# Values held, weights streamed on four column groups, and half of the exponentials straight from PSUM

## The chip, the cores and the metric

The program runs on all 8 cores of one Trainium2 chip (two dies of four cores). Each core computes its own 256 of the 2,048 output rows and stores them. The metric is the time of the slowest core in device microseconds. Engines: PE (TensorE: matmuls, and PEld its weight loads), DVE (VectorE), ACT (ScalarE), POOL (GpSimd), SP (SyncE, it only issues DMAs here). PE writes PSUM, eight banks of 512 f32 columns on 128 partitions; DVE and ACT read it, POOL doesn't.

## The reference, cut to what matters

`x` is 4 batches x 512 tokens x 128, `ctx` 4 x 77 x 128. Two layers follow each other. The change is in the first attention of layer 0:

```python
qm = split_heads(q @ Wq.T + bq)      # 16 heads of 8; q = layernorm(x)
km = split_heads(k @ Wk.T + bk)      # 77 keys from ctx
vm = split_heads(v @ Wv.T + bv)
scores = einsum('bnlh,bnph->bnlp', qm, km) / sqrt(8)
p = softmax(where(mask, scores, -1e8))
x1 = x + merge_heads(einsum('bnlp,bnph->bnlh', p, vm)) @ Wo.T + bo
```

Behind it come a self-attention over the 4 batches at each position (4 heads of 32), a mixture of 8 experts with a capacity of 256 tokens each (so each core has to know the gate of all tokens, and computes the first attention for all 16 blocks of 128), a second cross-attention that keeps the 32 largest of 77 scores per head, and a feed-forward part with a shift by one token. These are for the core's own rows only, and aren't changed.

## The kernel before, in words

The program is written by hand for each engine. A list of 796 steps, `ORDER`, says in which order each engine issues its steps: `walk` runs through it and each engine takes those whose names it has. So the order of the work on one engine is that of the list, and an engine that waits keeps waiting whatever stands behind it. Semaphores tie the engines together; `hold` leaves out a wait that an earlier one implies; `bank_free` lets a PE step wait until the readers of all earlier users of its PSUM bank are done, by the table `BANKS`.

Banks: `psS` four banks (one for each group of 4 heads; Sa is groups 0 and 1, Sb is 2 and 3), `T0` and `T1` for turns, `M0` and `M1` for products.

A unit u is one of 4 blocks x 4 batches; block j has units 4j to 4j+3. For a unit the steps are, with their engine and line:

- `sa`, `sb` (PE, L1106): scores of groups 0, 1 and of groups 2, 3. The queries of a group lie on 32 partitions and are the weights, the keys (4 heads x 77, each head's keys zero outside its 8 partitions) are streamed: 308 columns, K = 32.
- `mx` twice (DVE, L711): maxima of 8 heads each; `subA`, `subB` (DVE, L716, L723): scores less their maximum, from PSUM into `s0`, 616 columns each.
- `exp` (ACT, L481): one exponential of all 1232 columns with the scale 1/sqrt(8), into `e0`.
- `ta`, `tb`, `tc` (PE, L1117): ten turns of 128-column chunks of `e0`, across head borders, into T0, T1, T0; `ca`, `cb`, `cc` (ACT, L487, L492, L497, L498): copies into `pT`.
- `v` (PE, L1129): ten matmuls into M0. The weights (`pT`, 128 x 128, tokens as columns) are loaded, the values are streamed: `vblk0` has for each chunk the 27 columns of 3 heads (8 values and a one for the denominator), three times over, so 81 columns.
- `nm` (DVE, L738, L741): reciprocal of the 16 denominators, product with the 128 values into `at0`.

For a block: layernorm of the next block (`hstats`, `hroot`, `hshift`, `hnorm` L456, `hturn`, `hT`), queries (`hq`, `hqT`), and behind four units `ot` (PE: turns of `at0`), `aT` (ACT, L503: copy into `at0T`, with the bias bv), `op` (PE: projection, L1143), `xadd`, `zstats`, `znorm` (ACT, L463), `zturn`, and the self-attention (`qkva`, `qkvb`, `qs`, `qk` on POOL, `red`, `soft`, `mexp`, `softw`, `wv`, `total`, `mturn`, `proj`, `res`), then the gate. The list mixes this work of block j with the units of block j+1 and j+2. `fill` steps are PE matmuls without use that go to a bank in idle time.

Once for all: `vm` (PE) makes the values of all batches, `vkeep` (DVE, L663) masks them into `vsrc`, `vs0` to `vs2` (PE, L1048) spread them over the chunks' rows, `vmask` (DVE, L671) keeps of each row only its own head's. `wmix`, `kblk`, `kblk1s` (DVE) prepare weights and keys.

Behind nm@15 follow for the last block: op@3, xadd@3, zstats@3, znorm@3, qkva and qkvb of units 12 to 15, the self-attention and the gate, `places`, `cap`, the second layer's top-k (`tk`, DVE, L917 and L919) and the end.

## Time and profile before

| | before |
|---|---|
| median of 3 runs | 244.1 us (244.03 to 245.14) |
| profiled execution | 244.67 us, its slowest core's span 242.9 us |
| spans of the 8 cores | 239.5 to 242.9 us, mean granted clock 0.958 to 0.972 |
| PE, DVE busy | 198.3, 202.2 us (82%, 83%) |
| ACT, POOL busy | 90.4, 88.9 us (37%, 37%) |
| instructions of PE, DVE, ACT, POOL | 1266, 783, 200, 108 |

The profiled execution lies 1.8 us above its span (the start and end of the program) and 0.6 us above the median. Busy time is the time in which at least one instruction of the engine runs. A record is one instruction in the trace; an f32 matmul has two records, an f32 turn (a transpose by PE) one. The granted clock is a share of TensorE's full 2.4 GHz, so 0.50 is 1.2 GHz.

### The profile page before, as it was taken

The numbers are of one execution on the slowest core, as the hardware profiler recorded it, in microseconds if no ns is written. First come the engines' busy times: TensorE is split into PE (matmuls) and PEld (weight loads), VectorE is DVE, ScalarE is ACT, GpSimd is POOL, SyncE is SP. The second block draws the span as 40 slices with busy tenths as digits, with TensorE's granted clock in tenths as the row PEclk, the third lists the DMA queues.
The fourth block names the chain that finished last, engine by engine and source line by source line (L and its number), as shares of the span: only waits on it lengthen the run. The fifth ranks groups of instructions, "written<-read, shape, count | busy, mean of one in ns | idle before, by whom it ended". The sixth has DMA issues, their size and how long they took to land.

```text
span 242.9 us, 3949 instructions; the slowest of 8 cores (239.5 to 242.9 us)
## 1 busy us (share of the span) xinstructions
PE 198.3 (82%) x1266; PEld 136.0 (56%) x1266; DVE 202.2 (83%) x783; ACT 90.4 (37%) x200; POOL 88.9 (37%) x108
## 2 busy tenths in 40 slices
PE   5296999999999999898979988676777665778584
PEld 4144667789688959786869863233432211344373
DVE  0769868998989999999895669998579999999962
ACT  2042657676755955436440470210003020151031
POOL 0103010051252478149666664663126050241110
PEclk9589599999999999999995999999999999999999
DMA  2969910000000000000000000000000000000000
GB/s 61 186 252 348 395 39 0 4 0 3 0 0 3 1 0 3 0 3 0 1 3 3 0 0 0 3 0 1 0 0 0 4 0 1 0 0 1 0 3 22
DMA packets 2660, 8.13 MB, mean 33 GB/s; under 512 B 635, under 2 KB 1360, under 8 KB 2384
## 3 DMA queue, kind: packets, MB, share of 16 engines
q1 hardware_dynamic: 2208, 7.26, 9.1%
q10 hardware_dynamic: 432, 0.63, 0.9%
q8 instruction: 10, 0.16, 0.3%
q14 instruction: 10, 0.08, 0.1%
HBM read 7.75 MB, written 0.13 MB: 32 GB/s over the span
## 4 chain that ended last, share of the span: by engine, by line
DVE 47%; PE 34%; issue 8%; DMA 4%; POOL 3%; ACT 2%; SPq 0%; DVEq 0%; ACTq 0%; POOLq 0%
PE psM L1129 8%; DVE w1T L919 8%; DVE top L917 7%; PE psS L1106 5%; PE psM L1157 4%; PE psT L1117 4%; DMA ctx_sb<-in_ctxT 4%; DVE macc L844 3%; DVE vals L790 2%; DVE sc L767 2%; DVE top L711 2%; PE psT L1020 2%; DVE s L716 2%; PE psM L1169 1%; PE psM L1143 1%
## 5 line engine op out<-in xcount | busy, mean ns | idle before, releaser
L1129 PE MATMUL psM<-vblk,pT 128*128 128x81 f32 (+1 forms) x320 | 40.3, 282 | 1.8 <-ACT pT L498 1.8
L1129 PEld LDWEIGHTS psM<-vblk,pT 128*128 128x128 f32 (+1 forms) x320 | 39.0, 200 | 4.1 <-ACT pT L498 2.9
L1309 PE MATMUL psT<-warm_in 128*128 128x512 bf16 x84 | 22.2, 381 | 9.9 <-DVE top L917 5.1
L711 DVE TENSOR_REDUCE top<-psS 128x8 f32<-128x616 f32 x32 | 24.7, 793 | 4.2 <-PE psS L1106 3.8
L342 POOL TENSOR_TENSOR prod<-qkv 128x512 f32<-128x512 f32 x16 | 20.1, 1272 | 18.7 <-DVE qkv L760 14.6
L1117 PE MATMUL psT<-early,e 128*128 128x128 f32 (+1 forms) x160 | 24.8, 284 | 0.3 <-ACT pT L498 0.2
L1117 PEld LDWEIGHTS psT<-early,e 128*128 128x128 f32 (+1 forms) x160 | 19.0, 147 | 8.0 <-issue 5.8
L481 ACT ACTIVATE e<-s 128x1232 f32<-128x1232 f32 x16 | 19.5, 1225 | 2.2 <-DVE s L723 2.0
L1309 PEld LDWEIGHTS psT<-warm_in 128*128 128x128 bf16 x84 | 6.7, 99 | 23.0 <-DVE top L917 9.9
L318 POOL TENSOR_TENSOR rstd_x<-veps_x,power 128x4 f32<-128x4 f32 x4 | 4.1, 1019 | 42.5 <-DVE veps_x L697 42.5
L1106 PE MATMUL psS<-kblk,q0T 32*128 32x308 f32 x128 | 15.5, 488 | 3.0 <-DVE s L716 3.0
L1314 PE MATMUL psT<-warm_in 128*128 128x512 bf16 x46 | 16.3, 408 | 0.6 <-ACT z2T L549 0.4
L350 POOL TENSOR_TENSOR pair<-vals 128x256 f32<-128x256 f32 x16 | 12.8, 800 | 9.4 <-DVE vals L790 9.4
L1157 PE MATMUL psM<-weights,zT 128*128 128x384 f32 x32 | 13.1, 507 | 1.9 <-DVE qkv L760 1.1
L917 DVE MAX8 top<-w1T 128x8 f32<-128x77 f32 x96 | 14.5, 223 | 0.0
L1314 PE MATMUL psM<-warm_in 128*128 128x512 bf16 x40 | 12.3, 384 | 2.2 <-DVE oo L798 0.6
L919 DVE MATCH_REPLACE8 w1T<-top,w1T 128x77 f32<-128x77 f32 x64 | 13.4, 221 | 0.0
L716 DVE TENSOR_TENSOR s<-psS,top 128x616 f32<-128x616 f32 x16 | 12.7, 794 | 0.2
L723 DVE TENSOR_TENSOR s<-psS,top 128x616 f32<-128x616 f32 x16 | 12.7, 793 | 0.1
L790 DVE TENSOR_TENSOR vals<-qkv,scw 128x512 f32<-128x512 f32 x16 | 12.6, 807 | 0.1
L487 ACT ACTIVATE pT<-psT 128x512 f32<-128x512 f32 x16 | 9.5, 594 | 6.6 <-PE psT L1117 6.5
L492 ACT ACTIVATE pT<-psT 128x512 f32<-128x512 f32 x16 | 9.5, 596 | 5.8 <-PE psT L1117 5.6
(255 smaller groups left out, 405.3 us busy)
## 6 DMA issues: line engine op xcount, KB each, us to landing
w1T<-in_w1T SPq DMA_DIRECT2D x1, 2064.0 KB
w<-in_w SPq DMA_DIRECT2D x1, 2048.0 KB
xs<-in_x SPq DMA_DIRECT2D x3, 256.0 KB, 12.7
weights<-in_weights SPq DMA_DIRECT2D x1, 644.0 KB, 12.6
rows<-in_rows SPq DMA_DIRECT2D x1, 576.0 KB, 14.4
for_values<-in_value ACTq DMA_DIRECT2D x1, 314.5 KB, 9.7
consts<-in_consts SPq DMA_DIRECT2D x1, 292.5 KB, 13.3
xs<-in_x ACTq DMA_DIRECT2D x1, 256.0 KB, 6.3
```

The costliest lines, as they stand in the source:

```text
L342: e.tensor_tensor(prod[:, u % 2], qkv[:, l, None, 0:D].broadcast_to([P, B, D]), qkv[:, :, D:2 * D], ALU.mult)\
L481: e.activation(e0[:, u % 2], s0[:, u % 2].rearrange("p h k -> p (h k)"), ACT.Exp, scale=SCALE).then_inc(s["s_exp"], 1)
L711: e.tensor_reduce(top0[:, u % 2, 8 * n:8 * n + 8], scores_ps[:, 2 * n:2 * n + 2], AX, ALU.max).then_inc(s["s_max"], 1)
L716: e.tensor_tensor(s0[:, u % 2, 0:8].rearrange("p (g i) k -> p g i k", g=2), scores_ps[:, 0:2], top0[:, u % 2, 0:8].rearrange("p (g i) -> p ...
L917: ins = e.max(top[:, t, r, h], src[:, h])
L919: ins = e.match_replace(left[:, h], top[:, t, r, h], src[:, h], GONE)
L1106: ins = mm(psS[:, g, 0:GW], q0T[32 * g:32 * g + 32, j % 2, b], kblk0[32 * g:32 * g + 32, b].rearrange("p i k -> p (i k)"), start=True, sto ...
L1117: ins = tr(psT[0:CHUNK[c], n % 2, (c % 4) * P:(c % 4 + 1) * P], e0[:, u % 2, c * P:c * P + CHUNK[c]], ident)
L1129: ins = mm(pv_thrice[:, :, at:at + VB], pT[0:CHUNK[c], u % 2, c], v[:, None, :].broadcast_to([CHUNK[c], 3, VB]), start=(c == 0), stop=(c = ...
L1157: mm(psM[:, n, 0:3 * D], zT[:, b], Wt["inw"], start=True, stop=True).then_inc(s["q_made"], 1)
L1309: mm(T0, warm_in[:], warm_in[:, None, :].broadcast_to([P, 4, P]), start=True, stop=True, skip_group_check=True)
L1314: mm(dict(T0=T0, T1=T1, M0=M0, M1=M1)[bank], warm_in[:], warm_in[:, None, :].broadcast_to([P, 4, P]), start=True, stop=True, skip_group_ch ...
```

## The change

- **Values are held, weights are streamed.** In `v` the values `vblk0` are now the weights (128 rows x 32 columns: one group's 4 heads x 8), and `pT` (128 tokens) is streamed. The output of group g goes to partitions 32g to 32g+31 of M0, columns 0 to 127, so it comes out turned. A second row of matmuls with `dblk0` (ones where the row's head is the column's head) puts the denominator of each of the 128 output rows into columns 128 to 255. That is 2 x 3 chunks x 4 groups = 24 matmuls.
- Chunks are cut within a group (`GC` = 3 of 128, 128 and 52 of its 308 columns), so `ta`, `tb`, `tc` have 4 turns each; T1 holds groups 2 and 3, the third step the last chunk of all groups. `cc` is one copy of 52 partitions x 512; the other partitions of that part of `pT` are set to zero once by POOL.
- `nm` takes the reciprocal of 128 x 128 denominators and writes the product into `at0T` directly. `ot`, `aT` and `at0` go. The bias bv goes into the values (one more matmul in `vm` with a row of ones).
- **Half of the exponentials.** `subA` goes. `mx` gives the negated maximum, `expA` (ACT) is eight activations, one per head of groups 0 and 1, from PSUM with the negated maximum as bias, 77 columns each. `subB` adds the negated maximum for groups 2 and 3, and `exp` takes their 616 columns. The scale 1/sqrt(8) moves into the table `blk` that the keys are masked with; the second layer has its own table `blk1` in `consts`.
- **Scores in one step.** `sc` in place of `sa` and `sb` makes all four groups and waits for `expA` and `subB` of the unit before.
- `vs0` to `vs3` and `vmask` 0 to 3: 12 spread matmuls of 128 columns and 3 for the denominators, and four masking operations of 512, 512, 512 and 384 columns.
- `fin` lies in `mo`. `ORDER` is a new list of 770 steps (82 fills in place of 86; before nm@15 5 in place of 12).

```diff
+            def expA(u):
+                hold(e, "s_max", 2 * u + 1)
+                hold(e, "t_turned", 3 * (u - 1))
+                for h in range(2 * HG):
+                    ins = e.activation(e0[:, u % 2, h * KEYS:(h + 1) * KEYS], scores_ps[:, h // HG, h % HG], ACT.Exp, bias=top0[:, u % 2, h:h + 1])
+                ins.then_inc(s["s_expA"], 1)
+
             def exp(u):
-                e.wait_ge(s["s_subA"], u + 1)
                 e.wait_ge(s["s_subB"], u + 1)
                 hold(e, "t_turned", 3 * (u - 1))
-                e.activation(e0[:, u % 2], s0[:, u % 2].rearrange("p h k -> p (h k)"), ACT.Exp, scale=SCALE).then_inc(s["s_exp"], 1)
+                e.activation(e0[:, u % 2, 2 * GW:], s0[:, u % 2, 2 * HG:].rearrange("p h k -> p (h k)"), ACT.Exp).then_inc(s["s_exp"], 1)
...
             def cc(u):
-                e.wait_ge(s["t_turned"], 3 * u + 3)
+                hold(e, "t_turned", 3 * u + 3)
                 hold(e, "pv_made", u - 1)
-                e.activation(pT[:, u % 2, 8], T0[:, 0:P], ACT.Copy).then_inc(s["t_copiedA"], 1)
-                e.activation(pT[0:LAST, u % 2, 9], T0[0:LAST, P:2 * P], ACT.Copy).then_inc(s["t_copiedA"], 1)
-
-            def aT(j):
-                e.wait_ge(s["o_turned"], j + 1)
-                hold(e, "o_proj", j)
-                e.activation(flat(at0T), T1, ACT.Identity, bias=Cl["bv"]).then_inc(s["o_T"], 1)
+                hold(e, "ones_set", 4)
+                e.activation(flat(pT[0:GLAST, u % 2, 2]), T0[0:GLAST], ACT.Copy).then_inc(s["t_copiedA"], 1)
...
             def mx(i):
                 u, n = divmod(i, 2)
-                e.wait_ge(s["s_made"], 2 * u + n + 1)
-                e.tensor_reduce(top0[:, u % 2, 8 * n:8 * n + 8], scores_ps[:, 2 * n:2 * n + 2], AX, ALU.max).then_inc(s["s_max"], 1)
-
-            def subA(u):
-                e.wait_ge(s["s_max"], 2 * u + 1)
...
+                hold(e, "s_made", u + 1)
+                e.tensor_reduce(top0[:, u % 2, 8 * n:8 * n + 8], scores_ps[:, 2 * n:2 * n + 2], AX, ALU.max, negate=True).then_inc(s["s_max"], 1)
...
             def nm(u):
                 j, b = divmod(u, B)
                 e.wait_ge(s["pv_made"], u + 1)
                 hold(e, "pv_norm", 2 * u)
-                e.reciprocal(rden[:], pv[:, :, HD]).then_inc(s["pv_norm"], 1)
+                e.reciprocal(rden[:], M0[:, P:2 * P]).then_inc(s["pv_norm"], 1)
                 e.wait_ge(s["pv_norm"], 2 * u + 1)
-                hold(e, "o_turned", j - 1)
-                e.tensor_tensor(at0[:, j % 2, b].rearrange("p (h d) -> p h d", h=H), pv[:, :, 0:HD],
-                                rden[:, :, None].broadcast_to([P, H, HD]), ALU.mult).then_inc(s["pv_norm"], 1)
+                hold(e, "o_proj", j - 1)
+                e.tensor_tensor(at0T[:, j % 2, b], M0[:, 0:P], rden[:], ALU.mult).then_inc(s["pv_norm"], 1)
...
+            def scores(u):
+                j, b = divmod(u, B)
+                hold(e, "kblk0_made", b + 1)
+                hold(e, "h_qT", j + 1)
+                bank_free(e, "Sa", f"sc@{u}")
+                bank_free(e, "Sb", f"sc@{u}")
+                for g in range(G):
+                    ins = mm(psS[:, g, 0:GW], q0T[32 * g:32 * g + 32, j % 2, b], kblk0[32 * g:32 * g + 32, b].rearrange("p i k -> p (i k)"),
+                             start=True, stop=True)
+                ins.then_inc(s["s_made"], 1)
...
             def value(u):
-                hold(e, "t_copiedA", 3 * u + 3)
+                hold(e, "t_copiedA", 2 * u + 2)
                 hold(e, "t_copiedB", u + 1)
-                hold(e, "v_masked", 3)
+                hold(e, "v_masked", 4)
                 bank_free(e, "M0", f"v@{u}")
-
-                for c in range(NCH):
-                    at, v = FIRST[c] * VE, vblk0[0:CHUNK[c], c, u % B]
-                    ins = mm(pv_thrice[:, :, at:at + VB], pT[0:CHUNK[c], u % 2, c], v[:, None, :].broadcast_to([CHUNK[c], 3, VB]),
-                             start=(c == 0), stop=(c == NCH - 1), skip_group_check=True)
+                for at, den in ((0, False), (P, True)):
+                    for c in range(GC):
+                        for g in range(G):
+                            ins = mm(M0[HW * g:HW * g + HW, at:at + P], dblk0[:, c, u % B] if den else vblk0[:, c, g, u % B], pT[:, u % 2, slot(g, c)[0], slot(g, c)[1]],
+                                     start=(c == 0), stop=(c == GC - 1), skip_group_check=True)
                 ins.then_inc(s["pv_made"], 1)
...
-    Sa=dict(sa=("s_subA", 1, 0), qSa=("S_kept", 2, -1)),
-    Sb=dict(sb=("s_subB", 1, 0), qSb=("S_kept", 2, 0), hS=("hS_kept", 0, 1), hwt=("hw_T", 0, 1), hatm=("hat_set", 0, 1), hx=("x3_made", 0, 1)),
+    Sa=dict(sc=("s_expA", 1, 0), qSa=("S_kept", 2, -1)),
+    Sb=dict(sc=("s_subB", 1, 0), qSb=("S_kept", 2, 0), hS=("hS_kept", 0, 1), hwt=("hw_T", 0, 1), hatm=("hat_set", 0, 1), hx=("x3_made", 0, 1)),
```

The new order of a middle unit reads `... ca@2 subB@3 expA@3 hstats@3 tb@2 tc@2 cc@2 sc@4 hroot@3 cb@2 mx@8 ta@3 exp@3 hq@2 nm@1 ca@3 mx@9 tb@3 expA@4 tc@3 subB@4 v@2 ...`, and behind the last unit `... nm@15 proj@1 wv@10 total@9 wm2@0 res@1 wv@11 total@10 ystats@1 yturn@1 wt@2 b12t@0 op@3 ...`.

## Rows read from the trace of the kernel before

**Rows 1.** The page's head, and its part 1: busy us of each engine.
```profile
span 242.9 us, 3949 instructions; the slowest of 8 cores (239.5 to 242.9 us)
...
PE 198.3 (82%) x1266; PEld 136.0 (56%) x1266; DVE 202.2 (83%) x783; ACT 90.4 (37%) x200; POOL 88.9 (37%) x108
```

**Rows 2.** Busy time by stretch: length, PE, PEld, DVE, ACT, POOL, clock, DMA, GB/s.
```profile
20.00:131.00 111.00, 103.91 (x787) 84.65 (x787) 99.05 (x229) 62.49 (x129) 44.89 (x49) 0.95 0.10 37
...
131.00:243.00 112.00, 82.13 (x418) 43.87 (x417) 93.24 (x516) 23.04 (x62) 40.78 (x50) 0.99 0.01 2
...
33.30:78.30 45.00, 43.97 (x357) 35.20 (x355) 41.43 (x95) 29.32 (x59) 11.83 (x10) 1.00 0.00 1
78.30:126.50 48.20, 44.56 (x355) 37.48 (x353) 45.18 (x110) 25.68 (x54) 29.66 (x34) 1.00 0.01 2
```

**Rows 3.** Page part 5, costliest groups: busy us, mean ns, idle before and releaser.
```profile
L1129 PE MATMUL psM<-vblk,pT 128*128 128x81 f32 (+1 forms) x320 | 40.3, 282 | 1.8 <-ACT pT L498 1.8
L1129 PEld LDWEIGHTS psM<-vblk,pT 128*128 128x128 f32 (+1 forms) x320 | 39.0, 200 | 4.1 <-ACT pT L498 2.9
...
L711 DVE TENSOR_REDUCE top<-psS 128x8 f32<-128x616 f32 x32 | 24.7, 793 | 4.2 <-PE psS L1106 3.8
...
L1117 PE MATMUL psT<-early,e 128*128 128x128 f32 (+1 forms) x160 | 24.8, 284 | 0.3 <-ACT pT L498 0.2
...
L716 DVE TENSOR_TENSOR s<-psS,top 128x616 f32<-128x616 f32 x16 | 12.7, 794 | 0.2
```

**Rows 4.** Waits of DVE, 20 to 131 us: us in total, times, longest.
```profile
DVE top L711 <- PE psS L1106: 3.8, 5, 2.3
DVE qkv L760 <- PE psM L1157: 1.3, 3, 0.6
```

**Rows 5.** Value steps in time (start us, us), DVE behind the last, and the clock.
```profile
82.53 2.36 PE L1129 MATMUL psM<-vblk,pT 128*128 128x81 f32 x20
...
126.53 4.44 PE L1129 MATMUL psM<-vblk,pT 128*128 128x81 f32 x20 [1.76 <-ACT pT L498]
...
131.00 0.26 DVE L738 RECIPROCAL rden<-psM 128x16 f32<-128x16 f32 x1 [2.61 <-PE psM L1129]
...
128.00:130.00 2.00, 2.00 (x11) 0.50 0.03 8
```

**Rows 6.** One score step: its line in time; records in flight (PE, PEld), two slices.
```profile
85.26 0.80 PE L1106 MATMUL psS<-kblk,q0T 32*128 32x308 f32 x8
...
85.26:85.28 0.02, 0.02 (x4) 0.02 (x4) 1.00 0.00 0
...
85.38:85.40 0.02, 0.02 (x4) 0.02 (x8) 1.00 0.00 0
```

**Rows 7.** Groups by form: DVE's RECIPROCAL at two widths.
```profile
L738 DVE RECIPROCAL rden<-psM 128x16 f32<-128x16 f32 x16 | 4.0, 253 | 3.5 <-PE psM L1129 3.4
...
L830 DVE RECIPROCAL gval<-gsum 128x1 f32<-128x1 f32 x3 | 0.5, 155 | 0.0
```

**Rows 8.** Groups by form: ACT's activations.
```profile
L481 ACT ACTIVATE e<-s 128x1232 f32<-128x1232 f32 x16 | 19.5, 1225 | 2.2 <-DVE s L723 2.0 <-DVE s L716 0.2
...
L492 ACT ACTIVATE pT<-psT 128x512 f32<-128x512 f32 x16 | 9.5, 596 | 5.8 <-PE psT L1117 5.6
...
L463 ACT ACTIVATE zt<-x,shift_z,rstd_z 128x128 f32<-128x128 f32 x16 | 6.6, 482 | 1.7 <-DVE shift_z L731 1.5
...
L497 ACT ACTIVATE pT<-psT 128x128 f32<-128x128 f32 x16 | 4.4, 274 | 8.9 <-PE psT L1117 8.9
L498 ACT ACTIVATE pT<-psT 80x128 f32<-80x128 f32 x16 | 4.2, 265 | 0.0
L566 ACT ACTIVATE s<-e 128x616 f32<-128x616 f32 x4 | 2.9, 715 | 8.6 <-POOL e L389 8.6
...
L503 ACT ACTIVATE at0T<-psT,cols 128x512 f32<-128x512 f32 x4 | 2.7, 687 | 9.4 <-PE psT L1020 9.4
```

**Rows 9.** Line L671: masking of the values, ns min/median/max, first and last start.
```profile
L671 DVE TENSOR_TENSOR vblk<-psT,for_values x2: 599/600/602, 21.2 to 24.6; 128x432 f32<-128x432 f32 x2
```

More of the change, by code:

```diff
@@ L22 @@
 VB = VC * VE
+GC = -(-GW // P)
+GLAST = GW - (GC - 1) * P
+HW = HG * HD
 REP = 3 * KEYS
@@ L1380 @@
[L1380 to L1382 removed]
+ORDER = """fillT0@0 hstats@0 hroot@0 hshift@0 masks@0 k0m@0 k0c@0 vm@0 hnorm@0 kstand@0 hturn@0 vkeep@0 hT@0 hstats@1 hq@0 vs0@0 hqT@0 kblk@0 hroot@1
@@ L1385 @@
+up@0 acts@0 froot@2 half@0 zfs@2 down@0 fturn@2 end@0 fT@1 up@1 fillT0@81 acts@1 half@1 down@1 end@1""".split()
 def kernel(**inputs):
@@ L1429 @@
             np.full((P, 1), float(half > 0), f32),
+            (part[:, None] % 32 // HD == np.arange(HG)).astype(f32),
             (part[:, None] // HD == np.arange(H)).astype(f32),
```

202 lines of the change are left out of this document (97 added, 105 removed).

## The prediction, made before the change was run

> **What bounds the kernel now.** I read the page first [rows 1]: PE is busy for 82% of the span and DVE for 83%, ACT for 37%, so the question is which of the two full engines sets the pace in the part that the change touches. That part is the loop over 16 units (u = block x batch, steps `sa` to `nm`), and behind it stands a part that it doesn't touch. The view by stretches [rows 2] splits the span there: from 20 to 131 us PE is busy 103.9 of 111 us, DVE 99.1, ACT 62.5; from 131 us on PE 82 and DVE 93 of 112 us, with ACT at 23. Within the loop the eight units from v@0 to v@8 take 45.0 us (5.6 each; DVE 41.4, ACT 29.3) and the seven up to v@15 take 48.2 us (6.9 each, since the work of the second layer is mixed in; DVE 45.2, ACT 25.7). The reader is to see that DVE is at 92 to 94% in both halves and ACT at 65 and 53%: there is room on ACT only.
>
> Next the groups of lines [rows 3]. A unit costs PE one value step of 20 records (L1129, 40.3 us for all 16), two score steps (L1106, [rows 6]) and ten turns (L1117). L1129's loads are busy as long as its matmuls: each of its 128-column weights is loaded for only 81 streamed columns, so the load sets the pace of 2.36 us / 20 = 0.118 us per record. DVE pays two maxima and two subtractions, 0.79 us each.
>
> Then the waits of DVE [rows 4]: 3.8 us for scores and 1.3 us for PE's projections. The last value step is the odd one [rows 5]: PE waited 1.76 us for copies, the granted clock fell to 0.50, the step took 4.44 us instead of 2.36, and DVE stood 2.61 us for it. All this is PE's lateness, about 8 us of the 12 us that DVE idles between 20 and 131 us.
>
> The stretch behind nm@15 (131.6 us) holds the same chain in both kernels: last block's projection, second layer, gate, top-k. I carry its 111.3 us over unchanged. The turn of `at0` and its copy `aT` go from it, but in the new order op@3 still stands behind yturn@1, which waits for res@1 on DVE, so I count nothing for that.
>
> **The change, part by part.**
>
> *Value step (PE).* 10 matmuls become 24: 12 for the values, 12 for the denominators (HW = 32 equal columns each), in groups of four that write 32 partitions each. At two records per f32 matmul that is 48 records. If the four of a group run at once there are 12 rounds. The nearest row is the score step [rows 6]: four matmuls on four row groups, eight records; four loads and four matmuls are in flight together, the next four loads 0.11 us later, and all of it is over in 0.80 us. Row groups are not column groups, so this is a bound from one side. A round costs at best the 0.118 us of a record in L1129 and at worst the 0.155 us of a turn (24.8/160, also 128 streamed columns) [rows 3]: 12 rounds are 1.4 to 1.9 us, and I take 1.6. From the other side, nothing at once: 48 x 0.118 = 5.7 us. The taken value saves 16 x (2.36 - 1.6) = 12 us of PE.
>
> *Turns (PE).* A group of 308 columns is cut in 3 chunks, so 12 turns a unit in place of 10: 32 x 0.155 = +5.0 us. The 16 turns of `at0` go: -2.5 us. Setup: 30 records for 20 in the spread of the values and 2 for the bias, +1.4 us. PE in sum: about -8 us, and -2 us more if v@15 is not cold. Each value step now has a tiling of its own beside that of the scores; the score step's 0.80 us for two rounds holds such a change of tiling, and 1.6 us has 0.2 us for it.
>
> *Subtraction (DVE).* `subA` goes: 16 x 0.79 = -12.7 us. `subB` and both maxima stay, the negation is free in them.
>
> *Normalisation (DVE).* The denominators now come as 128 columns instead of 16, so `nm`'s RECIPROCAL is eight times as wide. The trace has it at two widths [rows 7]: 155 ns for 1 column and 253 ns for 16, that is 6.5 ns per column, six times a plain column (0.79 us for 616). At 128 columns: 155 + 127 x 6.5 = 0.98 us, +0.73 us a unit, 16 x 0.73 = +11.7 us. Bounds: as a plain operation 0.36 us (+1.7 us in all), and no shorter than now. I take 0.98, as both rows are of the same operation. The Trainium skill (VectorE: DVE Perf Modes, "First, the fixed hardware budget") says that the reciprocal is an iterative divide with a repeat count of 8; at that page's 0.96 GHz this is 8.3 ns per column, by estimate 1.2 us, and DVE's sum would be 3.4 us worse than mine. The slope of the trace is below that, but it rests on 15 columns.
>
> *Setup (DVE).* The masking of the values is 1920 columns in four operations for 1080 in three [rows 9], and the copy of the key mask 512 for 64: +1.5 us together. DVE in sum: -12.7 + 11.7 + 1.5 = +0.5 us. What the subtraction gives, the reciprocal takes. This is the core of the forecast: the fuller engine gets nothing off.
>
> *Exponentials (ACT).* One of 1232 columns (1.22 us) becomes one of 616 (0.715, the row of that width exists) and eight of 77 columns straight from PSUM, each with its own bias column. No row has that form. Per piece: a copy of 128 columns from PSUM takes 274 ns, less 51 x 0.83 is 232; two pointer operands add 208 ns in L463 (482 against 274), so one adds 104: 0.34 us alone. Back to back, L463 takes 6.6/16 = 0.41 us for 0.48, so each start is some 0.09 us before the last end: 0.245 us from start to start, 8 of them 2.0 us [rows 8]. Bounds: without any price of the pointer 8 x (0.232 - 0.09) = 1.1 us, without any overlap 8 x 0.34 = 2.7 us. A unit's ACT work: +2.0 - 0.51, +0.05 for the third copy (one of 512 columns for two small ones of 4.4 and 4.2 us in all), and -0.17 for `aT` (L503, 2.7 us over 16 units): +1.35 us, in sum +21.6 us. In the first half ACT comes to 29.3 + 8 x 1.35 = 40.1 of 45.0 us (89%), in the second to 35 of 48. It is hidden as long as ACT keeps ahead; its cover is the room seen in [rows 2].
>
> *Scores in one step.* `sc` waits for both `expA` (ACT) and `subB` (DVE) of the unit before. The banks' loop is then sc 0.75, first maximum 0.79, expA 2.0, and some 0.2 us of handing over: 3.75 us, under the 5.6 us of a unit. Behind sc on PE wait turns and the next value step; with 1.8 us of slack I cost it at nothing. If ACT is late with expA, this slack is gone first. `kblk1s` now also waits for consts_in, loaded long before its place. The memset of pT on POOL stands before hroot@0, which waited for DVE; nothing. The first v needs four masked parts instead of three: within the +1.5 us.
>
> **The sum.** From v@0 (33.4 us) to nm@15 (131.6 us) are 98.2 us, in which DVE works 89 (41.4 and 45.2, and some 2.4 behind 126.5 us). It stays at 89. Of the 9 us of idle time PE's relief takes away the cold last step and part of the waits for scores and projections; DVE will wait for expA at times instead. At 93 to 95% of use, against 91% now, the stretch is 94 to 96 us. I take -3 us. The profiled execution was 244.67 us (span 242.9), the median of the runs 244.1, so 0.6 us lower: 244.1 - 3 = 241.1, and with rounding towards no change 241.3 us.
>
> **The rivals.**
>
> *B, the reciprocal is cheap.* If its width costs a plain column, DVE loses 10 us more and PE's sum, some 85 us after the change, stands next: -9 to -10 us, 234.5. Against it speak both rows of [rows 7].
>
> *C, ACT takes DVE's place (slower).* Place: expA between the first maximum and the next sc. Price: without overlap between the small activations a set is 2.7 us, ACT gets 16 x 0.7 = 11 us more; the first half is then 45.7 us of ACT work in 45.0 us and at 93% use 49 us, +4 us, while the late half gains nothing: 248. It decides from about 0.30 us between starts. For it: ACT is strictly in order, with the copies that PE waits for behind expA. Against: every row of ACT back to back shows overlap.
>
> *D, the column groups don't run at once, or not at pace.* No row shows them. At 48 x 0.118 = 5.7 us a step PE has 16 x 3.3 = 53 us more, less than 5 of it in its idle time: 290. At half overlap, 2.9 us a step: PE gets +9 +3 us on 104 of 111 busy: 249. The Trainium skill (TensorE: Matmul & The Clock Gate, "Wait — 56ns, not 53.3ns?") states about 62 ns of sequencer time per MATMUL when the hardware decoder is off; by estimate 48 of them are 3.0 us. The eight of the score step started closer together than that, but eight is not 48.
>
> *E, the stretch is shorter and the rest gives it back*: the second layer's work, filled into PE and DVE gaps now, moves behind nm@15 (proj@1 does in the new order). Then 243.5 to 244.5.
>
> **Chances.** Forecast A 0.47 (238 to 243.5 by itself), B 0.08, C 0.20, D 0.10, E 0.15. 0.5% is what a measurement of this kernel can tell from no change, so the borders are 242.9 and 245.3. Faster: 0.41 of A and B, 0.49. Same: 0.06 of A, 0.13 of E, 0.19. Slower: C, D and the rest, 0.32. The range leaves out nearly all of D, half of B and a little of C: 235 to 250.
>
> **What would show it.** In the profile after: RECIPROCAL 128x128 at 0.9 to 1.1 us; value step of 48 records at 1.4 to 1.9 us, four in flight; the 77-column activations at 0.23 to 0.26 us from start to start; DVE's busy time within 2 us of 202, ACT's 110 to 113, PE's loop part down by 8 or more; v@15 at full clock. The forecast is wrong if DVE's sum falls by several us (B), if waits of DVE for PE's scores grow and end with expA (C), or if L1129's successor is over 2.4 us a step (D).

## The result and the profile after

The changed kernel takes 248.1 us (median of 5 runs, 247.6 to 250.1) against 244.0 us of the kernel before on the same chip: a ratio of 1.016 with a 95% interval of 1.012 to 1.020. It is slower, where the forecast was 241.3 us. (A time below is the median of all runs of a kernel, its ratio to the kernel before leaves out the runs in which one die ran slower at a lower granted clock or that lay over 1.5% above the kernel's fastest, so the two can differ.)

The profiled execution took 247.60 us, 1.8 us more than its slowest core's span, as before. It lies 2.9 us above the profiled execution of the kernel before, where the medians lie 4.1 us apart, so the account by stretches below explains 2.9 us. The head of the page of the changed kernel and its busy times, to be held against [rows 1]:

```profile
span 245.8 us, 4982 instructions; the slowest of 8 cores (240.9 to 245.8 us)
...
PE 198.6 (81%) x1738; PEld 127.2 (52%) x1738; DVE 201.1 (82%) x768; ACT 108.8 (44%) x308; POOL 89.6 (36%) x109
```

DVE's sum fell by 1.1 us, ACT's rose by 18.4 us, and PE's is where it was. The stretches of core 0, which was the slowest in both profiles (columns as in [rows 2]), show why PE's total says little:

```profile
20.00:131.00 111.00, 99.50 (x1287) 73.82 (x1286) 98.66 (x216) 81.43 (x238) 44.44 (x49) 1.00 0.10 37
131.00:246.00 115.00, 85.02 (x409) 45.03 (x409) 92.94 (x514) 22.31 (x61) 41.63 (x51) 0.96 0.01 2
```

Up to 131 us PE works 4.4 us less; behind it, in a stretch 3 us longer, it works 2.9 us more, with fewer records. The costliest groups of the page, to be held against [rows 3], [rows 7] and [rows 8]:

```profile
L486 ACT ACTIVATE e<-psS,top 128x77 f32<-128x77 f32 x128 | 29.2, 337 | 7.9 <-DVE top L720 7.9
...
L720 DVE TENSOR_REDUCE top<-psS 128x8 f32<-128x616 f32 x32 | 24.5, 792 | 5.8 <-PE psS L1111 5.6
...
L740 DVE RECIPROCAL rden<-psM 128x128 f32<-128x128 f32 x16 | 15.2, 951 | 0.8 <-PE psM L1137 0.8
L1137 PE MATMUL psM<-pT,vblk 128*32 128x128 f32 x384 | 13.8, 276 | 2.3 <-DVE at0T L743 2.3
...
L1137 PE MATMUL psM<-pT,dblk 128*32 128x128 f32 x384 | 13.5, 273 | 0.0
...
L725 DVE TENSOR_TENSOR s<-psS,top 128x616 f32<-128x616 f32 x16 | 12.7, 793 | 0.2
```

And the first value step and the eight exponentials in the timeline of core 0 (start us, us; to be held against [rows 5] and [rows 6]):

```profile
36.35 0.80 PE L1111 MATMUL psS<-kblk,q0T 32*128 32x308 f32 x8
37.08 0.86 PE L1137 MATMUL psM<-pT,vblk 128*32 128x128 f32 x24
37.76 0.84 PE L1137 MATMUL psM<-pT,dblk 128*32 128x128 f32 x24
...
38.06 1.83 ACT L486 ACTIVATE e<-psS,top 128x77 f32<-128x77 f32 x8
```

A value step of 48 records takes 37.08 to 38.60, 1.5 us; the wide reciprocal 0.95 us; eight exponentials 1.83 us. Each of these parts costs about what the forecast gave it. So the loss must lie in how the parts are joined. To find it I cut each core's span at five points that both kernels have: the first maximum, the first and the last reciprocal of `nm`, and the first MAX8 of the top-k. Medians of the 8 cores, and core 0 by itself, in us:

| stretch | before | after | core 0 before | core 0 after |
|---|---|---|---|---|
| start to first maximum | 22.2 | 21.9 | 21.7 | 22.1 |
| first maximum to nm@0 (setup) | 14.1 | 15.8 | 15.5 | 16.6 |
| nm@0 to nm@15 (the loop) | 91.8 | 90.8 | 93.8 | 90.8 |
| nm@15 to top-k (the tail) | 53.2 | 55.8 | 52.8 | 57.3 |
| top-k to end | 59.1 | 59.0 | 59.1 | 59.0 |

On core 0 the loop gives 3.0 us, just the sum that the forecast took; everything ahead of nm@0 costs 1.5 us and everything behind nm@15 4.4 us: +2.9 us, the difference of the two spans.

**The loop.** Windows of nm@0 to nm@15, first core 0 and then core 3 of the kernel before:

```profile
37.20:131.00 93.80, 89.66 (x703) 74.41 (x702) 84.60 (x194) 54.02 (x110) 43.18 (x47) 0.98 0.01 1
...
36.60:128.40 91.80, 87.66 (x704) 72.39 (x703) 84.59 (x194) 54.08 (x110) 41.59 (x44) 1.00 0.01 2
```

and of the changed kernel:

```profile
38.70:129.50 90.80, 81.23 (x1159) 60.50 (x1158) 83.44 (x183) 69.20 (x201) 38.04 (x43) 1.00 0.01 2
...
37.80:128.60 90.80, 81.23 (x1159) 60.52 (x1158) 83.44 (x182) 69.23 (x201) 37.97 (x43) 1.00 0.01 2
```

Core 0 of before is 2.0 us longer than core 3 at the same DVE work: that is the cold v@15 ("cold": PE at half clock) of [rows 5], and of the eight cores it alone lost by it (the others' loops are 91.8 to 92.0 us). On core 3 PE's work falls by 6.4 us, DVE's by 1.15 us, and the loop by 1.0 us. DVE's idle time was 7.2 us and is 7.4 us.

**The setup.** Windows of the same 13 us on core 3, before:

```profile
20.00:33.00 13.00, 10.38 (x68) 7.32 (x68) 11.64 (x24) 6.40 (x15) 1.47 (x1) 0.87 0.74 255
```

and after:

```profile
20.00:33.00 13.00, 12.97 (x59) 9.36 (x58) 9.10 (x26) 7.32 (x25) 1.09 (x2) 0.52 0.81 279
```

PE is busy without a break, with fewer records, at a granted clock of 0.52. In the kernel before, eight bf16 fills of 512 columns stand behind `k0m@0`, on core 3 from 11.6 to 15.3 us, and the granted clock, 0.50 up to 16 us, is 0.98 from there on; it falls once more between 25 and 33 us (0.79). The new order has no fill there, and its core 3 stays at 0.50 until past 31 us, though PE hardly pauses from 14 us on.

**The tail.** Here the changed kernel carries its own comparison. In the same execution, core 2 passed from nm@15 to the top-k in 53.6 us and core 0 in 57.3 us, with nm@15 at 129.7 and 129.5 us. PE of core 2 in the timeline:

```profile
138.15 1.04 PE L1082 MATMUL psM<-early,w12t 128*128 128x128 f32 x8
139.58 1.13 PE L1172 MATMUL psM<-weights,moT 128*128 128x128 f32 x8 [0.39 <-ACT w L454]
...
142.84 1.04 PE L1185 MATMUL psM<-wgc,ooT 128*128 128x8 f32 x8
...
145.49 1.53 PE L1160 MATMUL psM<-weights,zT 128*128 128x384 f32 x4 [0.46 <-ACT macc L549]
```

and the same instructions on core 0:

```profile
138.87 1.91 PE L1082 MATMUL psM<-early,w12t 128*128 128x128 f32 x8
140.71 2.05 PE L1172 MATMUL psM<-weights,moT 128*128 128x128 f32 x8
...
146.16 1.40 PE L1185 MATMUL psM<-wgc,ooT 128*128 128x8 f32 x8
...
148.99 1.53 PE L1160 MATMUL psM<-weights,zT 128*128 128x384 f32 x4 [0.53 <-ACT macc L549]
```

Eight matmuls take 1.9 to 2.05 us in place of 1.04 to 1.13, and the projection that everything behind waits for starts 3.5 us later. Core 7 has the same episode; cores 1, 3 and 4 have a shorter one while L1160 runs (on core 3 2.11 and 2.40 us for 1.53 and 1.51, tails of 55.7 to 56.0 us); cores 2, 5 and 6 have none and tails of 53.5 to 53.6 us, near the 53.2 us of the kernel before. The metric takes the worst core, and here five of eight cores had such an episode.

The kernel before was not free of them. On its cores 1 to 4 the same projection ran at half clock too; on core 3

```profile
142.26 4.51 PE L1157 MATMUL psM<-weights,zT 128*128 128x384 f32 x8
```

where cores without it need 1.53 and 1.56 us for each half. Those four tails are 53.3 to 53.5 us, the other four 52.6 to 53.1 us. So there the episode came with less than 1 us, in the new order with 2.1 to 2.5 us, and the long one with 3.7 us. What is left between cores without this episode, 0.4 to 1.0 us, belongs to the new order itself and was not followed up.

### The profile page after: what moved, and what is told of

The parts are those of the page before. It is cut to its first block, busy times and chain, and to the rows that moved or that the text cites. A ratio compares the mean times of both kernels' runs of the same rounds, so it can differ in the third digit from the quotient of the medians.

```text
span 245.8 us, 4982 instructions; the slowest of 8 cores (240.9 to 245.8 us)
## 1 busy us (share of the span) xinstructions
PE 198.6 (81%) x1738; PEld 127.2 (52%) x1738; DVE 201.1 (82%) x768; ACT 108.8 (44%) x308; POOL 89.6 (36%) x109
## 4 chain that ended last, share of the span: by engine, by line
DVE 53%; PE 31%; issue 7%; DMA 3%; POOL 2%; ACT 2%; SPq 0%; DVEq 0%; ACTq 0%; POOLq 0%
DVE w1T L920 8%; DVE top L918 7%; DVE rden L740 5%; DVE top L720 4%; DVE vals L791 4%; PE psT L1125 4%; DMA ctx_sb<-in_ctxT 3%; DVE macc L845 3%; PE psM L1160 3%; PE psM L1137 3%; PE psS L1111 3%; DVE sc L768 3%; PE psM L1101 2%; PE psT L1053 2%; PE psT L1021 2%
## 5 line engine op out<-in xcount | busy, mean ns | idle before, releaser
L486 ACT ACTIVATE e<-psS,top 128x77 f32<-128x77 f32 x128 | 29.2, 337 | 7.9 <-DVE top L720 7.9
L1125 PE MATMUL psT<-early,e 128*128 128x128 f32 (+1 forms) x192 | 28.7, 283 | 0.0
L1125 PEld LDWEIGHTS psT<-early,e 128*128 128x128 f32 (+1 forms) x192 | 21.6, 135 | 9.4 <-issue 4.5
L1312 PEld LDWEIGHTS psT<-warm_in 128*128 128x128 bf16 x84 | 6.5, 99 | 22.4 <-DVE top L918 10.5
L740 DVE RECIPROCAL rden<-psM 128x128 f32<-128x128 f32 x16 | 15.2, 951 | 0.8 <-PE psM L1137 0.8
L1137 PE MATMUL psM<-pT,vblk 128*32 128x128 f32 x384 | 13.8, 276 | 2.3 <-DVE at0T L743 2.3
L1111 PE MATMUL psS<-kblk,q0T 32*128 32x308 f32 x128 | 14.0, 510 | 1.9 <-DVE s L725 1.2
L1160 PE MATMUL psM<-weights,zT 128*128 128x384 f32 x32 | 12.7, 511 | 2.8 <-DVE at0T L743 2.0
L1137 PE MATMUL psM<-pT,dblk 128*32 128x128 f32 x384 | 13.5, 273 | 0.0
L1317 PE MATMUL psM<-warm_in 128*128 128x512 bf16 x35 | 12.2, 396 | 1.6 <-DVE at0T L743 0.5
L1137 PEld LDWEIGHTS psM<-pT,vblk 128*32 128x32 f32 x384 | 9.6, 109 | 6.4 <-issue 4.6
L725 DVE TENSOR_TENSOR s<-psS,top 128x616 f32<-128x616 f32 x16 | 12.7, 793 | 0.2
L492 ACT ACTIVATE e<-s 128x616 f32<-128x616 f32 x16 | 11.6, 724 | 0.2 <-DVE s L725 0.2
## 6 DMA issues: line engine op xcount, KB each, us to landing
xs<-in_x SPq DMA_DIRECT2D x3, 256.0 KB, 12.2
```

The costliest lines, as they stand in the source:

```text
L486: ins = e.activation(e0[:, u % 2, h * KEYS:(h + 1) * KEYS], scores_ps[:, h // HG, h % HG], ACT.Exp, bias=top0[:, u % 2, h:h + 1])
L740: e.reciprocal(rden[:], M0[:, P:2 * P]).then_inc(s["pv_norm"], 1)
L1111: ins = mm(psS[:, g, 0:GW], q0T[32 * g:32 * g + 32, j % 2, b], kblk0[32 * g:32 * g + 32, b].rearrange("p i k -> p (i k)"), start=True, sto ...
L1125: ins = tr(psT[0:rows_, n % 2, slot(g, c)[1] * P:(slot(g, c)[1] + 1) * P], e0[:, u % 2, at:at + rows_], ident)
L1137: ins = mm(M0[HW * g:HW * g + HW, at:at + P], dblk0[:, c, u % B] if den else vblk0[:, c, g, u % B], pT[:, u % 2, slot(g, c)[0], slot(g, c) ...
L1312: mm(T0, warm_in[:], warm_in[:, None, :].broadcast_to([P, 4, P]), start=True, stop=True, skip_group_check=True)
```

## The experiments

Theory 1: the loop follows the sum of DVE's work, one for one; the wide reciprocal takes what the subtraction gave. Theory 2 (rival C): the eight exponentials on ACT and the scores in one step set the loop. Theory 3: setup and tail lose by TensorE's half clock, since fills are missing.

**A reciprocal of 16 columns.** Layer 0's first attention is then normalised with wrong denominators.

```diff
-                e.reciprocal(rden[:], M0[:, P:2 * P]).then_inc(s["pv_norm"], 1)
+                e.reciprocal(rden[:, 0:H], M0[:, P:P + H]).then_inc(s["pv_norm"], 1)
...
-                e.tensor_tensor(at0T[:, j % 2, b], M0[:, 0:P], rden[:], ALU.mult).then_inc(s["pv_norm"], 1)
+                e.tensor_tensor(at0T[:, j % 2, b].rearrange("p (h d) -> p h d", h=H), M0[:, 0:P].rearrange("p (h d) -> p h d", h=H),
+                                rden[:, 0:H, None].broadcast_to([P, H, HD]), ALU.mult).then_inc(s["pv_norm"], 1)
```

> The changed kernel with one edit: nm takes the reciprocal of 16 of the 128 denominator columns and multiplies by those (so the attention of layer 0 is normalised by the wrong numbers in this kernel; nothing else is left out). DVE gets 16 x 0.70 = 11 us less, all other work and the order are the same. Theory 1 (DVE's sum sets the loop): the loop from nm@0 to nm@15, 90.8 us, falls by 0.5 to 0.65 us a unit, to 81 to 84 us, and the time from 248.1 to 238 to 241 us. Theory 2 (the small exponentials on ACT and the score banks' loop set it): the loop falls by less than 3 us, since DVE only waits longer for scores. Theory 3 (what was lost lies outside the loop, with the clock): says nothing of the loop; the stretches ahead of nm@0 (15.8 us from the first maximum) and behind nm@15 (55.8 us to the top-k) stay as they are within 1 us.

240.6 us, ratio 0.984 (0.973 to 0.996). Its loop is 83.3 us; on core 4:

```profile
39.20:122.50 83.30, 80.23 (x1158) 60.32 (x1158) 73.09 (x182) 68.57 (x201) 37.85 (x43) 1.00 0.01 2
```

DVE has 10.35 us less than in the changed kernel, the loop 7.5 us less, as theory 1 expected. It no longer follows one for one, and PE is now busy 96% of it: DVE rules, and that PE stands next, at about 83 us, is read from this share. The tail answers rival E: the loop is 7.5 us shorter in the same order and with the same matmul records in it (1158), and yet the cores with at most one short half-clock episode (1, 4, 5 and 7) need 53.3 to 53.9 us behind nm@15, much as in the changed kernel. Next to nothing is given back.

**One exponential in place of eight.** All eight heads of groups 0 and 1 get the bias of the first one, in one activation of 616 columns.

```diff
-                for h in range(2 * HG):
-                    ins = e.activation(e0[:, u % 2, h * KEYS:(h + 1) * KEYS], scores_ps[:, h // HG, h % HG], ACT.Exp, bias=top0[:, u % 2, h:h + 1])
+                ins = e.activation(e0[:, u % 2, 0:2 * GW].rearrange("p (g n) -> p g n", g=2), psS[:, 0:2, 0:GW], ACT.Exp, bias=top0[:, u % 2, 0:1])
```

> The changed kernel with one edit: expA is one activation of 616 columns with the bias of the first head, in place of eight of 77 with their own (so the exponentials of 7 of the 8 heads have the wrong maximum taken off). ACT gets 16 x 1.1 = 18 us less and the score banks come free 1.1 us earlier. Theory 1: the loop stays at 89 to 91 us and the time within 1.5 us of 248.1. Theory 2: the loop falls by 5 us or more, to 86 or less, and the time to 243 or less. Theory 3: as theory 1.

246.8 us, ratio 1.005 (1.000 to 1.011). Its loop, on core 5:

```profile
38.30:129.00 90.70, 80.88 (x1159) 60.58 (x1159) 83.45 (x182) 55.49 (x105) 37.98 (x43) 1.00 0.01 2
```

ACT has 13.7 us less and the loop is 0.1 us shorter. The exponentials' half of theory 2 falls; its other half, the scores in one step, is tried further down.

**Fills put back.** 7 behind `k0m@0`, and 15 behind nm@15 (behind proj@1, op@3, y1t@0, gt@0, moeb@1, y1t@2).

```diff
-... masks@0 k0m@0 k0c@0 vm@0 ...
+... masks@0 k0m@0 fillT1@222 fillT1@223 fillT1@224 fillT0@225 fillT1@226 fillT0@227 fillT1@228 k0c@0 vm@0 ...
```

> The changed kernel with 22 more fills (512 columns of bf16): seven behind k0m, where the kernel before had them, and 15 in PE's waits behind nm@15. Theory 3 (the clock): the granted clock rises at about 15 us instead of 33 us, the stretch from the first maximum to nm@0 goes from 15.8 to 14 to 15 us, the one from nm@15 to the top-k from 55.8 to about 53.5 us (that of the cores that had no half clock there), and the time from 248.1 to 243.5 to 245.5 us. Theories 1 and 2: the fills only add PE work, the time stays at 247.5 to 249; if the fills stand in the way of the chain, 249 to 250.

245.4 us, ratio 0.996 (0.990 to 1.003). First maximum to nm@0 is 12.8 us in place of 15.8, and less than the 14.1 of before. The 13 us shown above, now on core 3 of this kernel:

```profile
20.00:33.00 13.00, 10.38 (x107) 7.32 (x107) 12.83 (x33) 11.22 (x35) 4.33 (x4) 1.00 0.78 271
```

PE gets 107 records done in 10.4 us, where it had 59 in 13. That settles the setup: 3.0 us for seven fills. That they act through the clock is seen in the two kernels above, which lack them: on four of their sixteen cores the granted clock rose by itself by 15.8 to 20.9 us, and these need 12.8 to 12.9 us as well; on the others it is 0.50 until 28 us or later (one has no record), and they need 15.1 to 16.6 us. At full clock the new setup is thus 1.3 us shorter than the old one, although it has more work, and with it the whole kernel can't be told from the one before. The loop is 90.8 us as before the fills. The tail is 55.1 us, against 55.8 and an expected 53.5: cores with a half-clock episode at 141 to 146 us have 55.1 to 55.5 us, those without 53.5 to 53.6. So the fills that I set there don't prevent it, and theory 3 is shown for the tail only in the price of an episode, not in its cure.

**The kernel before with a wide reciprocal.** All 9 columns of each head go through the reciprocal, and the product takes the last.

```diff
-                e.reciprocal(rden[:], pv[:, :, HD]).then_inc(s["pv_norm"], 1)
+                e.reciprocal(rden[:], pv).then_inc(s["pv_norm"], 1)
```

> The kernel before with one edit: nm takes the reciprocal of all 144 columns of its product and uses the 16 denominators of them, so the result is the same and DVE gets 16 x (1.09 - 0.25) = 13.4 us more. PE and ACT are as before. Theory 1 (DVE sets the pace of this loop too): the loop goes from 91.8 us to 101 to 105 us, the time from 244.0 to 253 to 257. Against it (PE sets the pace before): DVE had some 8% of idle time, so the loop grows by less than 6 us, to under 250.

259.1 us, ratio 1.058 (1.041 to 1.074); loop 104.9 us, 13.1 us more. The group on core 3, from 35 to 139.8 us:

```profile
L738 DVE RECIPROCAL rden<-psM 128x144 f32<-128x144 f32 x15 | 15.8, 1051 | 1.0 <-PE psM L1129 0.9
```

Each reciprocal takes 0.80 us more. The loop's 13.1 us is not all DVE's: on six of the cores PE ran parts of it at half clock (granted 0.92 to 0.95), and their loops are 104.6 to 107.6 us. On cores 6 and 7, the least disturbed, it is 102.5 us; core 6:

```profile
36.70:139.20 102.50, 90.00 (x704) 73.65 (x703) 95.34 (x195) 53.72 (x110) 41.40 (x44) 0.98 0.01 1
```

DVE has 10.75 us more than in the kernel before and the loop 10.5 to 10.7 us more. So the kernel before was bound by DVE's sum in the loop too. The time lies above what I expected (253 to 257 us).

**The value step alone.** The subtraction of groups 0 and 1 is back on DVE, with one exponential of 1232 columns.

```diff
+            def subA(u):
+                hold(e, "s_max", 2 * u + 1)
+                hold(e, "s_exp", u - 1)
+                e.tensor_tensor(s0[:, u % 2, 0:8].rearrange("p (g i) k -> p g i k", g=2), scores_ps[:, 0:2],
+                                top0[:, u % 2, 0:8].rearrange("p (g i) -> p g i", g=2)[:, :, :, None].broadcast_to([P, 2, HG, KEYS]),
+                                ALU.add).then_inc(s["s_subA"], 1)
...
-                e.activation(e0[:, u % 2, 2 * GW:], s0[:, u % 2, 2 * HG:].rearrange("p h k -> p (h k)"), ACT.Exp)
+                e.activation(e0[:, u % 2], s0[:, u % 2].rearrange("p h k -> p (h k)"), ACT.Exp)
```

> The changed kernel with the exponential part undone: the subtraction of groups 0 and 1 is back on DVE (616 columns a unit), one exponential of 1232 columns; the value step, the wide reciprocal and the order stay as changed. Theory 1 (the loop from nm@0 to nm@15 takes what DVE's work takes, one for one): 16 x 0.79 = 12.7 us more on DVE, the loop goes from 90.8 to 102 to 104 us, time 258 to 261 us. Rival (PE's smaller work shows as soon as the subtraction doesn't depend on ACT, so the value step by itself is worth something): the loop stays at or under 96 us, time at or under 253 us.

260.1 us, ratio 1.063 (1.058 to 1.067). Its loop is 101.4 us, on core 7:

```profile
32.60:134.10 101.50, 84.43 (x1162) 62.52 (x1163) 92.16 (x194) 54.12 (x92) 38.00 (x43) 0.98 0.01 2
```

The value step by itself makes the loop 9.6 us longer than before, though it takes PE's work down from 87.7 to 84.4 us. It was not a relief of the right engine. Against the changed kernel DVE has 8.7 us more here and the loop 10.6 us (10.0 on core 2, whose PE kept its full clock), so the sum is not quite the whole of it: DVE also waits longer.

**The exponentials alone.** The old value step, its narrow reciprocal and the turns of `at0` stay; the order is the new one, with 7 fills behind `k0m@0` and `ot`, `aT` set ahead of `op`. Held against the changed kernel:

```diff
-                for at, den in ((0, False), (P, True)):
...
+                for c in range(NCH):
+                    at, v = FIRST[c] * VE, vblk0[0:CHUNK[c], c, u % B]
+                    ins = mm(pv_thrice[:, :, at:at + VB], pT[0:CHUNK[c], u % 2, c], v[:, None, :].broadcast_to([CHUNK[c], 3, VB]),
```

> The exponential part alone: eight exponentials from PSUM, one subtraction, scores of all groups in one step, on the old value step (20 records of 128-column loads) with its 16-column reciprocal and the turns of at0; the order is that of the changed kernel, with 7 fills set behind k0m@0. Theory 1 by DVE's sum alone: the loop is 91.8 - 12.7 = 79 us, time 229 to 233 us. Theory 1 with PE as next bound (core 3 of the kernel before: PE busy 89.6 of 94 us between 33 and 127 us): the loop can't go under PE's 86 to 89 us, time 238 to 242 us. Rival (eight exponentials on ACT set the pace): the loop is over 90 us, time over 243 us.

246.8 us, ratio 1.009 (1.007 to 1.012), outside all that I expected of theory 1; the numbers are those that I gave the rival, in which eight exponentials on ACT set the pace (loop over 90 us, time over 243 us). The loop is 96.7 us in the median, and on core 7:

```profile
35.20:130.40 95.20, 88.32 (x715) 73.02 (x714) 73.95 (x182) 68.20 (x215) 38.23 (x43) 1.00 0.00 1
```

DVE works only 74 of 95 us. PE is busy 93%, with the old work. Whom DVE waits for, on the same core from 35.2 to 130.4 us:

```profile
DVE rden L737 <- PE psM L1129: 7.2, 12, 1.4
DVE x L746 <- PE psM L1143: 6.1, 3, 2.5
DVE top L717 <- PE psS L1105: 3.9, 6, 1.1
```

It waits for PE, at the value step, the projection and the scores, and no wait of PE for the exponentials is among PE's longest. So the rival's number came without its mechanism: with DVE 10.6 us lighter PE stands next, and its 88.3 us of work alone keep the loop above 88 us. The loop is even longer than PE's sum. Part of that is my order, which was made for another kernel; what share I can't say. In this order the two parts of the change need each other: each by itself makes the loop longer (101.4 and 96.7 us against 91.8), and together they come to 90.8.

**The reciprocal on ACT, as exp(-ln(x)).**

```diff
+            def rd(u):
+                e.wait_ge(s["pv_made"], u + 1)
+                hold(e, "pv_norm", 2 * u)
+                e.activation(rden[:], M0[:, P:2 * P], ACT.Ln).then_inc(s["ln_made"], 1)
+                e.wait_ge(s["ln_made"], u + 1)
+                e.activation(rden[:], rden[:], ACT.Exp, scale=-1.0).then_inc(s["pv_norm"], 1)
```

> The changed kernel with the reciprocal taken off DVE: ACT makes it as exp(-ln(x)) of the 128 denominator columns from PSUM, two activations in place of DVE's RECIPROCAL of 0.95 us; 7 fills behind k0m@0. Theory 1: DVE has 15.2 us less, PE (83.7 of 94 us busy on core 3 between 33 and 127 us) becomes the next bound, so the loop is 80 to 84 us as with the 16-column reciprocal, first maximum to nm@0 12 to 13.5 us, time 234 to 238 us. Rival (the longer way from value step over two activations to DVE, and ACT's strict order, hold up PE's M0 bank): the loop stays over 87 us, time over 241 us.

293.5 us, ratio 1.201 (1.198 to 1.205). I had overlooked the tables. The groups of ACT on core 5:

```profile
L492 ACT ACT_TABLE_LOAD x16 | 20.5, 1283 | 0.3
L494 ACT ACT_TABLE_LOAD x16 | 20.5, 1283 | 0.3
```

Two loads of 1.28 us a unit, 41 us in all. The Trainium skill (ScalarE: Activation LUTs, "Table sets: the hidden batching unit") says that one set holds both functions, so that ln and then exp need one load. The trace disagrees where the loads are placed automatically: 32 of them, two for each unit.

**The same with one table**, loaded by hand at the start; the set with tanh is loaded behind the last exponential.

```diff
-            e.activation(table_in[:], ones[:, 0:1], ACT.Exp)
+            table(6)
...
+                if i == 3:
+                    table(0)
```

> As the kernel with exp(-ln(x)) on ACT, but with one table for both functions, loaded once at the start, and the table of tanh loaded once late: the table loads of 1.28 us between the functions are gone (34 of them, 43 us of ACT). Theory 1 (DVE's sum, with PE next): loop 80 to 84 us, first maximum to nm@0 12 to 14 us, time 234 to 239 us. Rival (two more activations in ACT's strict order and a longer way from value step to nm hold up PE's M0 bank): loop over 87 us, time over 241 us.

245.7 us, ratio 0.989 (0.981 to 0.997). Two table loads are left. The loop on core 2, 88.6 to 90.3 us on the eight:

```profile
33.90:124.20 90.30, 82.20 (x1151) 60.94 (x1151) 69.97 (x167) 74.37 (x225) 38.20 (x43) 0.98 0.01 2
```

DVE has 13.5 us less than in the changed kernel and the loop only 0.5 us less, 2.1 us less on the four cores whose PE kept its full clock there (88.6 to 88.7 us): here the expectation of theory 1 missed and its rival held. DVE's longest wait of that core says for whom:

```profile
DVE at0T L752 <- ACT rden L497: 13.2, 12, 1.8
```

The reciprocal now waits its turn in ACT's order, behind exponentials and copies, and DVE stands for it: what it is spared, it waits. Theory 1 is true as long as nothing that DVE waits for becomes later.

**The same with the 15 fills behind nm@15.**

> The same with 15 fills behind nm@15 (behind proj@1, op@3, y1t@0, gt@0, moeb@1 and y1t@2). If the half clock behind nm@15 is what made the changed kernel's stretch there 2.6 us longer, and fills cure it, the stretch from nm@15 to the top-k goes from 55 to 56 us to 53.5 to 54.5 us, and the time is 1 to 2 us under that of the kernel without them; if the fills stand in the way of useful matmuls, it stays at 55 us or over.

244.6 us, ratio 0.994 (0.989 to 0.999), not the 1 to 2 us less that I expected. The tail, here from the product of nm@15 on (a point about 1 us later than its reciprocal in the other kernels), is 53.3 us in the median, and 53.3 to 53.7 us on every core, against 53.8 to 54.4 without these fills. Without them each of the eight cores has 3.4 us at half clock, beginning 7 to 8 us behind nm@15 (the granted clock from 130 to 142 us is 0.86); with them none has (1.00 on all eight from 124 to 142 us). So here the fills do keep an episode away, and it is worth 0.5 us.

**The reciprocal on ACT for every second unit, and for one in four.** On DVE for the others; both with all fills.

```diff
+        def onact(u):
+            return u % 2 == 1
```

> The changed kernel with fills behind k0m@0 and behind nm@15, and the reciprocal as exp(-ln(x)) on ACT for every second unit only, on DVE for the others. DVE has 7.6 us less than in the changed kernel, ACT 4.7 us more. If the loop of the kernel with all 16 reciprocals on ACT (88.6 to 90.3 us) is held by ACT's order and DVE's sum still rules below that, the loop is 85 to 87 us and the time 238 to 241 us. If what holds it is a wait that every new activation brings, the loop is 88 to 91 us as with all 16, time 241 to 244 us.

> The same with the reciprocal on ACT for the last unit of each block only: DVE 3.8 us less than in the changed kernel, ACT 2.4 us more. By DVE's sum the loop is 87 us, time 240 to 242 us. If the activations' waits take it back, it is 89 to 91 us and 242 to 245 us.

With one in four: 241.4 us, ratio 0.986 (0.981 to 0.990), faster than both kernels. With every second one the six runs took 240.0 to 249.1 us, 245.1 in the median, and there is no ratio; the profiled execution is the fastest of them. In both kernels nm@15 has its reciprocal on ACT, so the loop has to be measured from the product of nm@0 to the product of nm@15. Core 3 of the changed kernel, of one in four and of every second one:

```profile
38.80:129.60 90.80, 80.42 (x1151) 59.86 (x1151) 83.45 (x181) 68.23 (x197) 38.89 (x44) 1.00 0.01 2
...
33.80:123.00 89.20, 80.34 (x1152) 59.83 (x1153) 79.83 (x177) 69.93 (x205) 37.97 (x43) 1.00 0.01 2
...
34.40:123.10 88.70, 80.76 (x1153) 59.92 (x1154) 76.06 (x173) 71.59 (x213) 38.18 (x43) 1.00 0.01 2
```

DVE has 3.6 and 7.4 us less than in the changed kernel, the loop 1.6 and 2.1 us less. So in both the second expectation holds for the loop: the activations bring waits that take most of it back (the time with one in four fits the first). The waits of these two cores in the same windows:

```profile
DVE at0T L761 <- ACT rden L502: 2.3, 3, 1.0
...
DVE at0T L761 <- ACT rden L502: 4.6, 6, 1.3
```

With all sixteen on ACT it was 13.2 us. That one in four is faster than the kernel before has several sources: by the medians of the cores its loop is 2.6 us shorter (89.3 against 91.9 from product to product) and its setup 1.3 us (12.8 against 14.1), while it is 1.8 us longer from the product of nm@15 to the top-k (54.7 against 52.9) and 1.5 us from there on (60.6 against 59.1), where six of its cores have half-clock episodes; and in its profile the first maximum comes at 19.7 us in place of 22.2, a time whose median lies anywhere from 19.9 to 22.4 us in the profiles of the other kernels. So part of its gain may not be the kernel's.

**Scores in two steps.** As `sa` and `sb`, the first waiting for `expA` only and the second for `subB` only, with 7 fills behind `k0m@0`.

```diff
-    Sa=dict(sc=("s_expA", 1, 0), qSa=("S_kept", 2, -1)),
-    Sb=dict(sc=("s_subB", 1, 0), qSb=("S_kept", 2, 0), hS=("hS_kept", 0, 1), hwt=("hw_T", 0, 1), hatm=("hat_set", 0, 1), hx=("x3_made", 0, 1)),
+    Sa=dict(sa=("s_expA", 1, 0), qSa=("S_kept", 2, -1)),
+    Sb=dict(sb=("s_subB", 1, 0), qSb=("S_kept", 2, 0), hS=("hS_kept", 0, 1), hwt=("hw_T", 0, 1), hatm=("hat_set", 0, 1), hx=("x3_made", 0, 1)),
```

> The changed kernel with the scores again in two steps, the first (groups 0, 1) waiting only for the exponentials from PSUM, the second only for the subtraction, both in the same place of the order; 7 fills behind k0m@0. If the relief of PE was lost because all scores now wait for both readers of the unit before, the first maximum comes sooner and the loop goes from 90.8 to 88 to 89.5 us, time 243 to 244.5 us. If it was lost since DVE's work sets the loop whatever PE does, the loop stays at 90.5 to 91.2 us, time 244.5 to 246 us.

246.0 us, ratio 1.006 (1.000 to 1.011); the loop is 90.7 us, on core 1:

```profile
33.50:124.30 90.80, 81.74 (x1159) 60.79 (x1158) 83.59 (x183) 69.38 (x202) 38.01 (x43) 1.00 0.01 2
```

One step or two makes no difference to the loop, so the other half of theory 2 falls too. The setup is 12.8 us here with the seven fills alone. The changed kernel and three variations of it, in fills, exponentials and scores, lie within 0.1 us of each other there (90.7 to 90.8), at a DVE sum within 0.2 us (83.4 to 83.6); that is the clearest sign of what sets it.

## Why the prediction was wrong, point by point

- *Value step 1.6 us, PE 8 us lighter.* Measured 1.5 us, and 8.4 us less in core 0's loop (89.66 to 81.23). Rival D falls: the four column groups run together. The Trainium skill (TensorE: Matmul & The Clock Gate, "Wait — 56ns, not 53.3ns?") gives some 62 ns per MATMUL for the case that the hardware decoder is off, by estimate 3.0 us a step; 48 records in 1.5 us are 32 ns each, so that bound did not hold here.
- *Reciprocal 0.98 us.* Measured 0.951, 6.2 ns per column between 16 and 128 columns and again between 128 and 144. Rival B falls. The estimate of 1.2 us from the Trainium skill (VectorE: DVE Perf Modes, "First, the fixed hardware budget") is too high by a quarter (and would have added 3.7 us to DVE's sum, not 3.4).
- *DVE's sum +0.5 us.* Measured -1.1 us on the page, also near nothing: the core of the forecast, that the fuller engine gets almost nothing off, was right, and the kernels with the narrow and with the wide reciprocal show that this sum sets the loop.
- *Exponentials 2.0 us, ACT +21.6 us, hidden.* Measured 1.83 and +18.4 us, and hidden: rival C gave 248 us, which is what came, but by a mechanism that one exponential in place of eight refutes.
- *"I take -3 us".* This step failed in its reason and was met in its number by luck, on one core. By the median of the eight cores the loop gave 1.0 us. On core 0 it gave 3.0 us: 2.0 are the cold v@15, which the forecast took as the kernel's and which only that core had, and 1.0 is DVE's sum. Of "the waits for scores and projections" that PE's relief should take away nothing went. On core 3 DVE's waits for PE in the loop before were

```profile
DVE qkv L760 <- PE psM L1157: 1.3, 3, 0.6
DVE top L711 <- PE psS L1106: 1.2, 3, 0.7
```

and after

```profile
DVE top L720 <- PE psS L1111: 2.2, 3, 1.0
DVE qkv L761 <- PE psM L1160: 1.1, 1, 1.1
```

I read them as waits for a result that comes at a certain point of the order, not for an engine that has too much to do; that a lighter PE made them no shorter is measured, the reason is not.

- *"I carry its 111.3 us over unchanged".* This is the step that turned the sign. Core 0's stretch from nm@15 to the end went from 111.9 to 116.3 us, +4.4. In the median of the cores it was +2.6 us up to the top-k. PE ran part of the same instructions at half clock: core 2 of the same execution, which did them at full clock, needed 53.6 us up to the top-k where core 0 needed 57.3, so 3.7 us of the 4.4 are this. What sets off the episode isn't settled: the order there is new, with fewer fills ahead of it, yet with the same 15 fills short episodes came on five of eight cores in one kernel and six of eight in another, while in two more with them no core had one in the first 40 us.
- *Setup.* The forecast put +1.5 us of masking on DVE and +1.4 us on PE there and had nothing for the fills, although the diff takes them from 12 to 5 ahead of nm@15. That term was put at nothing without a reason. The stretch lost 1.7 us in the median, and seven fills give back 3.0: what it paid was PE at half clock, for which DVE's masking waited. The page has that as `DVE vblk L677 <- PE psT L1053`, 2.0 us, a wait that the kernel before didn't have among its longest. The work that the forecast had counted does not show beside it: the setup is 12.8 us at full clock, against 14.1 before.
- *Rival E* (the rest gives it back) had 0.15. Its number did not come, and its mechanism isn't seen: where the loop was 7.5 us shorter in the same order, the tail of the least disturbed cores stayed at 53.3 to 53.9 us.

So the terms for the value step, the reciprocal, the exponentials and DVE's sum were sound, and the sum was made over the wrong length. The span is loop + setup + tail, and the two that the change "doesn't touch" are touched by the order of the work around them.
